# A Mamba and ternary-weight kernel on one core: partitions reordered to (state pair, channel, state), and its start and end rearranged

**Profiler page.** The page is one execution under the profiler, slowest core; times in us unless marked ns, Lnnn a source line. Parts: engine busy times, 40 slices in busy tenths (PEclk is TensorE's granted clock), DMA queues, the critical chain, the costliest instruction groups (busy, mean ns, idle before and its releaser), DMA issues. The chain is left out here.

```text
span 889.6 us, 9750 instructions
## 1 busy us (share of the span) xinstructions
PE 649.1 (73%) x2648; PEld 265.6 (30%) x2648; DVE 797.9 (90%) x819; ACT 689.5 (78%) x1150; POOL 790.6 (89%) x385
## 2 busy tenths in 40 slices
PE   8668786868777685868788685867788786567574
PEld 4323131323323131323333131323233231223223
DVE  2378999999799999999999999999999989999956
ACT  2497887986888887887888887987988787965604
POOL 0297999999998999999998999999998999999823
PEclk9979697978799898898989898999889797967697
DMA  2684746483675647384585547393675647385003
GB/s 64 129 233 95 168 71 123 98 182 79 126 185 104 131 96 147 80 167 116 123 188 98 119 107 153 80 180 105 127 162 102 128 97 146 82 177 175 24 0 95
DMA packets 79285, 108.09 MB, mean 122 GB/s; under 512 B 40832, under 2 KB 54144, under 8 KB 78976
## 3 DMA queue, kind: packets, MB, share of 16 engines
q1 hardware_dynamic: 79232, 107.48, 55.6%
HBM read 33.80 MB, written 6.55 MB: 45 GB/s over the span
## 5 line engine op out<-in xcount | busy, mean ns | idle before, releaser
L568 POOL TENSOR_TENSOR dbx<-step_rep,bc_rep 128x1024 f32<-128x1024 f32 x192 | 451.9, 2372 | 13.2 <-DMA step_rep<-step 11.2
L815 ACT ACTIVATE da_ps<-step_rep,neg_a 128x512 f32<-128x512 f32 x384 | 259.2, 700 | 73.1 <-DVE hs L1084 71.9
L578 POOL TENSOR_TENSOR ch<-hs,bc_rep 128x1024 f32<-128x1024 f32 x120 | 284.1, 2369 | 24.8 <-DVE hs L1084 17.5
L1084 DVE TENSOR_TENSOR_SCAN hs<-da_ps,dbx 128x512 f32<-128x512 f32 x192 | 220.7, 1202 | 22.7 <-ACT da_ps L815 14.8
L1084 DVE TENSOR_TENSOR_SCAN hs<-da_ps,carry,dbx 128x512 f32<-128x512 f32 x192 | 232.5, 1262 | 6.1 <-ACT da_ps L815 6.1
L1338 PE MATMUL y_ps<-ch,stack 128*32 128x512 f32 x1024 | 158.7, 695 | 86.5 <-POOL ch L578 45.8
L742 ACT ACTIVATE dbx_tok<-c_ps,b_cols 128x256 f32<-128x256 f32 x256 | 157.0, 716 | 22.9 <-PE c_ps L1390 18.1
L1329 PE MATMUL c_ps<-x_dbl,select 128*128 128x512 f32 x160 | 102.6, 728 | 35.2 <-DVE ch L995 30.4
L1285 PE MATMUL pre<-h_t,w_conv 128*128 128x512 f32 x248 | 119.5, 626 | 10.3 <-ACT xs L692 6.8
L995 DVE TENSOR_TENSOR ch<-hs,c_ps 128x2048 f32<-128x2048 f32 x56 | 126.5, 2259 | 0.0
L1402 PE MATMUL da_ps<-ident,dbx_tok 128*128 128x128 f32 x512 | 77.8, 287 | 35.1 <-DVE hs L1084 34.2
(11 more groups left out here) (179 smaller groups left out, 621.2 us busy)
## 6 DMA issues: line engine op xcount, KB each, us to landing
step_rep<-step SPq DMA_DIRECT2D x128, 512.0 KB, 8.9
bc_rep<-bc_rows SPq DMA_DIRECT2D x48, 512.0 KB, 4.7
h_res<-in_L_attn_hidden_states SPq DMA_DIRECT2D x4, 512.0 KB, 8.1
x_rows<-xn SPq DMA_DIRECT2D x7, 256.0 KB, 7.7
h_in<-in_L_attn_hidden_states SPq DMA_DIRECT2D x3, 512.0 KB, 8.3
xn_rows<-xhat SPq DMA_DIRECT2D x6, 256.0 KB, 2.0
bc_rep<-x_rows SPq DMA_DIRECT2D x1, 1536.0 KB, 13.0
step_rep<-xn_rows SPq DMA_DIRECT2D x1, 1536.0 KB, 6.7
```

Source lines behind the costliest of these rows:

```text
L568: nc.gpsimd.tensor_tensor(dbx[:, j % DBX_RING], dtx_rep[:, r], b_rep[:, s % 2, k, :].unsqueeze(1).to_broadcast([P, 2, CHUNK]), ALU.mult).t ...
L578: nc.gpsimd.tensor_tensor(ch[:, n % RING], hs[:, n % RING], c_rep[:, s % 2, k, :].unsqueeze(1).to_broadcast([P, 2, CHUNK]), ALU.mult).then ...
L815: nc.scalar.activation(bank, dt_rep[:, r, e, :], ACT.Exp, scale=neg_a[:, half_of(unit), 2 * (unit % 2) + e, g, k:k + 1]).then_inc(da_ready, 1)
L1084: nc.vector.tensor_tensor_scan(in_scan_order(hs[:, n % RING, e, :], s), in_scan_order(factor, s), in_scan_order(term, s), initial, ALU.mul ...
```

**Starting point.**

| what | value |
|---|---|
| time, median of 3 | 889.14 us |
| the profiled execution, time / span | 891.39 us / 889.6 us |
| busy: PE / DVE / ACT / POOL | 73% / 90% / 78% / 89% |
| dBx and C products on POOL (L568, L578) | 451.9 us, 284.1 us |
| decays on ACT (L815, both forms) | 259.2 us, 84.2 us |
| DMA queue 1 | 107.48 MB, 55.6% of 16 engines' span |
| step_rep<-step: issues, time to landing | 128, 8.9 us |
| bc_rep<-bc_rows: issues, time to landing | 48, 4.7 us |

**Task.**

```python
def mamba_dir(h, ...):
    x, z = split(h @ W_in.T)                       # 256 channels each
    x = silu(causal_conv4(x) + conv_b)
    dt, Bm, Cm = split(x @ Wx.T, [64, 16, 16])
    dt = softplus(dt @ Wdt.T + bdt)
    dA  = exp(dt[..., None] * -exp(A_log))         # per channel and state
    dBx = (dt * x)[..., None] * Bm[:, :, None, :]
    hc_t = dA_t * hc_{t-1} + dBx_t                 # scan over 1024 tokens
    y = (hc * Cm).sum(states) + x * D
    return (y * silu(z)) @ W_out.T
x = layernorm(h + mamba_fwd(h) + flip(mamba_rev(flip(h))))
xn = (x - mean) * rsqrt(var + 1e-3) * ln_gamma + ln_beta
beta = mean(abs(W)); w_q = clip(round(W / (beta + 1e-5)), -1, 1)
gamma = max(abs(xn))                               # over the whole tensor
xq = clip(xn * 128 / gamma, -128 + 1e-5, 128 - 1e-5)
out = layernorm(x + (xq @ w_q) * gamma * beta / 128)
```

**Change tried.** Within a tile the partitions are ordered (state pair, channel, state) and no longer (channel, state). The tile of token products gets the same order, so `scale_tokens` writes its 256 columns 8 bytes apart and no longer 16. The selecting and summing constants follow. A replication of rows becomes two transfers of 64 partitions each; the semaphores' counts follow. At the start the first SiLU and softplus read PSUM with their bias, the weights are transposed before the second half of the first convolution, and the first projection starts with one half. At the end the last units are summed before the first half of the output product; the maximum over partitions is taken by TensorE (a diagonal of the maxima times ones) and a reduction in place of GpSimd's all-reduce; and GpSimd clips six of the eight pieces, VectorE two. Waits that follow the new order are left out below.

```diff
 QUAD, BLOCK = 4, 32
+NEAR = 2
+FAR = QUAD // NEAR
...
         LAST_ORDER = (0, 1, 2, 3, 4, 5, 7, 6)
+        VECTOR_CLIPS, POOL_CLIPS = (0, 1), ((2, 3, 4, 5), (7, 6))
+        ones, one_each = h_t[:, 0:P], w_raw[:]
+        gamma, inverse, scale_out, scale, limit, minus_limit = (tiny[:, k:k + 1] for k in range(5, 11))
+        def clip(eng, j):
+            t = slice(j * CHUNK, (j + 1) * CHUNK)
+            return eng.tensor_scalar(xn_t[:, t], xn_t[:, t], limit, minus_limit, ALU.min, ALU.max)
...
                     rows = step[k:k + BLOCK, r // 2].rearrange("p c t -> p (c t)")
-                    sp.dma_start(step_rep[:, r, e].rearrange("p c t -> p (c t)"),
-                                 rows.unsqueeze(1).to_broadcast([BLOCK, QUAD, 2 * CHUNK])).then_inc(step_in[r], 16)
+                    for j in range(FAR):
+                        to = slice(BLOCK * NEAR * j, BLOCK * NEAR * (j + 1))
+                        sp.dma_start(step_rep[to, r, e].rearrange("p c t -> p (c t)"),
+                                     rows.unsqueeze(1).to_broadcast([BLOCK, NEAR, 2 * CHUNK])).then_inc(step_in[r], 16)
...
                     sp.wait_ge(ch_pool, pool_c(*before(b, s)))
-                rows = bc_rows[s, QUAD * k:QUAD * (k + 1)].rearrange("n c t -> n (c t)")
-                sp.dma_start(bc_rep[:, s % 2, k].rearrange("p c t -> p (c t)"),
-                             rows.unsqueeze(0).to_broadcast([BLOCK, QUAD, 2 * CHUNK])).then_inc(bc_in[s % 2][k], 16)
+                for j in range(FAR):
+                    to = slice(BLOCK * NEAR * j, BLOCK * NEAR * (j + 1))
+                    rows = bc_rows[s, QUAD * k + NEAR * j:QUAD * k + NEAR * (j + 1)].rearrange("n c t -> n (c t)")
+                    sp.dma_start(bc_rep[to, s % 2, k].rearrange("p c t -> p (c t)"),
+                                 rows.unsqueeze(0).to_broadcast([BLOCK, NEAR, 2 * CHUNK])).then_inc(bc_in[s % 2][k], 16)
...
             last_norms()
-            pool.wait_ge(max_ready, 2 * BATCH + 1)
-            nc.gpsimd.partition_all_reduce(tiny[:, 5:6], tiny[:, 4:5], P, REDUCE.max).then_inc(all_max, 1)
+            nc.gpsimd.memset(ones, 1.0).then_inc(ones_ready, 1)
+            pool.wait_ge(limits_ready, 1)
+            pool.wait_ge(xn_in, 16)
+            for j in POOL_CLIPS[0]:
+                clip(nc.gpsimd, j).then_inc(clipped_pool, 1)
             for c in range(len(LAST_PIECES)):
+                if c == 1:
+                    for j in POOL_CLIPS[1]:
+                        clip(nc.gpsimd, j).then_inc(clipped_pool, 1)
...
                     act.wait_ge(conv_ps, DT * (q + 1))
-                    bank = c_ps[:, 0, :] if zero else pre[:]
-                    nc.scalar.activation(xs[:, par, 1, :], bank, ACT.Silu, bias=conv_b[:, g, 1:2]).then_inc(conv_sb, 1)
-                    act.wait_ge(conv_sb, DT * q + 1)
+                    nc.scalar.activation(xs[:, par, 1, :], pre[:], ACT.Silu, bias=conv_b[:, g, 1:2]).then_inc(conv_sb, 1)
+                    act.wait_ge(conv_sb, DT * q)
...
                             act.wait_ge(dbx_ps, turned(*before_it, k))
-                    nc.scalar.activation(dbx_tok[k][:, 2 * f + t, :, i], c_ps[:, 1, t * INNER:(t + 1) * INNER], ACT.Identity,
+                    nc.scalar.activation(dbx_tok[k][:, 2 * f + t, :, i // NEAR, :, i % NEAR],
+                                         c_ps[:, 1, t * INNER:(t + 1) * INNER].rearrange("p (a d) -> p a d", d=BLOCK), ACT.Identity,
...
             act.wait_ge(conv_b_in, 16)
-            prepare(0, 0, "take conv0")
+            act.wait_ge(conv_ps, 1)
+            nc.scalar.activation(xs[:, 0, 0, :], pre[:], ACT.Silu, bias=conv_b[:, FWD, 0:1]).then_inc(conv_sb, 1)
             copy_ht(0, 1)
-            prepare(0, 0, "silu")
+            act.wait_ge(conv_ps, 2)
+            act.wait_ge(conv_sb, 1)
+            nc.scalar.activation(xs[:, 0, 1, :], c_ps[:, 0, :], ACT.Silu, bias=conv_b[:, FWD, 1:2]).then_inc(xs_ready, 1)
...
-            prepare(0, 0, "take u0")
-            act.wait_ge(u_taken, 1)
-            nc.scalar.activation(step[:, 0, 0, :], u[:, 0], ACT.Softplus).then_inc(first_dt, 1)
-            prepare(0, 0, "take u1")
-            act.wait_ge(u_taken, 2)
-            nc.scalar.activation(step[:, 1, 0, :], u[:, 1], ACT.Softplus).then_inc(dt_ready, 1)
+            for a in range(DT):
+                act.wait_ge(u_ps, a + 1)
+                nc.scalar.activation(step[:, a, 0, :], c_ps[:, 1, :] if a else pre[:], ACT.Softplus,
+                                     bias=bdt[:, FWD, a:a + 1]).then_inc(u_taken, 1)
...
             dve.wait_ge(ident_ready, 1)
-            nc.vector.tensor_reduce(stack[:], ident[:].rearrange("p (d i) -> p d i", i=QUAD), X, ALU.add).then_inc(select_ready, 1)
-            nc.vector.tensor_copy(select[:].rearrange("p k (d i) -> p k d i", i=QUAD),
-                                  ident[:, STATES:2 * STATES].rearrange("p (k i) -> p k i", i=QUAD).unsqueeze(2)
-                                  .to_broadcast([P, STATES // QUAD, BLOCK, QUAD])).then_inc(select_ready, 1)
-            nc.vector.tensor_copy(spread.rearrange("p j (d i) -> p (j d) i", i=QUAD),
-                                  ident[:].unsqueeze(2).to_broadcast([P, P, QUAD])).then_inc(select_ready, 1)
-            nc.vector.tensor_reduce(state_of[:], ident[:].rearrange("p (d i) -> p i d", i=QUAD), X, ALU.add)
+            nc.vector.tensor_reduce(stack[:], ident[:].rearrange("p (h d l) -> p d h l", h=FAR, l=NEAR), mybir.AxisListType.XY, ALU.add).then_inc(select_ready, 1)
+            nc.vector.tensor_copy(select[:].rearrange("p k (h d l) -> p (k h) d l", h=FAR, l=NEAR),
+                                  ident[:, STATES:2 * STATES].rearrange("p (k l) -> p k l", l=NEAR).unsqueeze(2)
+                                  .to_broadcast([P, STATES // NEAR, BLOCK, NEAR])).then_inc(select_ready, 1)
+            for h in range(FAR):
+                ins = nc.vector.tensor_copy(spread.rearrange("p j (h d l) -> p j h d l", h=FAR, l=NEAR)[:, :, h],
+                                            ident[:].rearrange("p (j d) -> p j d", d=BLOCK).unsqueeze(3)
+                                            .to_broadcast([P, TT, BLOCK, NEAR]))
+            ins.then_inc(select_ready, 1)
+            nc.vector.tensor_reduce(state_of[:].rearrange("p (h l) -> p h l", l=NEAR),
+                                    ident[:].rearrange("p (h d l) -> p h l d", h=FAR, l=NEAR), X, ALU.add)
...
             largest(BATCH - 1, 1)
-            gamma, inverse, scale_out, scale, limit, minus_limit = (tiny[:, k:k + 1] for k in range(5, 11))
             dve.wait_ge(max_ready, 2 * BATCH)
-            nc.vector.tensor_reduce(tiny[:, 4:5], part_max[:], X, ALU.max).then_inc(max_ready, 1)
-            def clip(c):
-                t = slice(c * CHUNK, (c + 1) * CHUNK)
-                nc.vector.tensor_scalar(xn_t[:, t], xn_t[:, t], limit, minus_limit, ALU.min, ALU.max).then_inc(clipped, 1)
+            chained(nc.vector.tensor_reduce(tiny[:, 4:5], part_max[:], X, ALU.max))
+            nc.vector.tensor_scalar(one_each, ident[:], tiny[:, 4:5], None, ALU.mult).then_inc(max_ready, 1)
             dve.wait_ge(all_max, 1)
+            chained(nc.vector.tensor_reduce(gamma, da_ps[:, 2, 0:P], X, ALU.max))
+            nc.vector.tensor_scalar(limit, gamma, (QB - QUANT_EPS) / QB, None, ALU.mult).then_inc(small_dve, 1)
+            nc.vector.tensor_scalar(minus_limit, gamma, -(QB - QUANT_EPS) / QB, None, ALU.mult).then_inc(limits_ready, 1)
             nc.vector.reciprocal(inverse, gamma).then_inc(small_dve, 1)
             nc.vector.tensor_scalar(scale_out, gamma, tiny[:, 2:3], 1.0 / QB, ALU.mult, ALU.mult).then_inc(small_dve, 1)
-            nc.vector.tensor_scalar(limit, gamma, (QB - QUANT_EPS) / QB, None, ALU.mult).then_inc(small_dve, 1)
             small[0] += 3
-            chained(nc.vector.tensor_scalar(minus_limit, gamma, -(QB - QUANT_EPS) / QB, None, ALU.mult))
+            dve.wait_ge(small_dve, small[0])
...
-            clip(LAST_ORDER[0])
+            dve.wait_ge(limits_ready, 1)
+            clip(nc.vector, VECTOR_CLIPS[0]).then_inc(clipped, 1)
...
-            for j in LAST_ORDER[1:]:
-                clip(j)
+            for j in VECTOR_CLIPS[1:]:
+                clip(nc.vector, j).then_inc(clipped, 1)
...
                 elif taps[0] == 0 and q:
-                    pe.wait_ge(conv_sb, DT * q + 1)
+                    pe.wait_ge(conv_sb, DT * q)
...
+            def make_first_x_dbl():
+                pe.wait_ge(weights_sb, 1)
+                pe.wait_ge(conv_sb, 1)
+                nc.tensor.matmul(pre[:], wx_half(FWD, 0), xs[:, 0, 0, :], start=True, stop=False)
+                pe.wait_ge(xs_ready, 1)
+                nc.tensor.matmul(pre[:], wx_half(FWD, 1), xs[:, 0, 1, :], start=False, stop=True).then_inc(x_dbl_ps, 1)
...
                 pe.wait_ge(scanned, 2 * UNITS * group + half - DA_BANKS + 1)
-                at = P * half_of(n) + BLOCK * (2 * (n % 2) + e)
+                at = QUAD * half_of(n) + 2 * (n % 2) + e
```

(60 more changed lines are left out.)

**Predicted.** The prediction took GpSimd to set the pace in the middle, VectorE close behind, and the end to be all on the path: 889.1 - 4 - 3 - 2 - 1 = 879.1 us, so 879 us, 871 to 886 in 8 of 10 cases.

**Outcome.** Faster: a run takes 1.0% less time than it did.

| | us |
|---|---|
| new kernel, median of 4 runs (877.15 to 882.20) | 879.64 |
| kernel before on the same chip, median of 4 (886.14 to 889.66) | 888.63 |
| ratio, 95% interval | 0.9897, 0.9871 to 0.9922 |
| the same in a second set: 879.92 against 887.99 | 0.9907, 0.9878 to 0.9937 |
| profiled execution of the new kernel, time / span | 877.15 / 875.2 |

The change is worth about 9 us.

The account below looks back on a forecast made before the run.

Parts of the forecast that it names:

- middle: Middle of the kernel: shorter ScalarE token products only close gaps of GpSimd, which sets the pace; 4 us won.
- maximum: End: 3.77 us of issue and 0.39 us of all-reduce become an estimated 1.2 us; 3 us won.
- clips: End: of VectorE's seven clips after the first, 3.19 us, one stays; GpSimd's small power operations queue; 2 us won.
- last units: End: summing them ahead of the output product takes up to its 0.89 us off the chain; 1 us won.
- bound of 10 to 20 us for the whole middle: Middle, 714 us: the very most won by closing GpSimd's gaps, if late decays make them.
- the two stretches that I named: Middle: two stretches of 102 us with GpSimd busy 96.60 and 101.72 us, so gaps of 0.3 to 5.4 us.
- The token product itself: ScalarE's 256 products of 716 ns: 100 to 200 ns less each, 25 to 50 us of ScalarE's time.
- my way to the other side (905 us): 15 later groups: doubled transfers land later, GpSimd waits 1.5 us a group, less 6 us at the end; slower: 0.07.
- Start: Start of the kernel: shorter softplus chain against one more issue ahead of the first replication; counted at 0.

**Why the prediction came out right, and where its reasoning did not.**

I forecast 879 us as the sum 889.1 - 4 (middle) - 3 (maximum) - 2 (clips) - 1 (last units); 879.6 us were measured, 0.9897 of the time before. The same terms came out as 5.3, 2.8, 1.4 and nothing. That the sum hit so closely is partly luck: the middle was too small by 1.3 us, and the three terms of the end were too large by 1.8 together. The main cause is the shorter write step of ScalarE's token product. With the old order put back and the new start and end kept, the kernel took 885.24 us against 879.92 for the new one on the same chip: the order is worth 5.3 of some 9 us (the intervals against the kernel before, 0.9943 to 0.9984 and 0.9878 to 0.9937, do not meet), and the end about 4 in the profiles.

- **The middle: the size was near, the reason was wrong.** I said that GpSimd sets the pace, because it was the busiest engine, and that ScalarE could only close its gaps. With 16.4 us of GpSimd's work left out, the scans from first to last took 803.9 us, as in the new kernel (803.2 and 805.6), and GpSimd idled for as long; the median fell by some 4 us (0.9854 of the time before against 0.9897), within the noise, where I had reckoned with 12 if GpSimd led. My bound of 10 to 20 us for the whole middle does not follow from the two stretches that I named, which give 2 to 38; GpSimd's idle time there was 19.0 us (714 less 695.0 busy). And the 4 us were a choice within it, not worked out from anything, so that they came near 5.3 is luck. VectorE was 739 us busy of 770, whether or not GpSimd had that work. The gain shows at VectorE: its waits for decays of ScalarE and for issue, from 60 to 830 us, were 32.4 us on average in four profiles with the old order and 27.2 us in six with the new one. That is as much as the 5.3 us: shorter token products on ScalarE bring the decays sooner that VectorE's scans wait for. That GpSimd looked fuller still (751 us) did not mean that it led. No run took work off VectorE, so that it leads is argued from its waits and not shown; how much of GpSimd's work would show if VectorE had none of these waits stays open too.
- **More off ScalarE does not go on paying.** The first 227 ns off each of 256 products brought 5.3 us. Half of the products' columns left out (490 to 372 ns) brought nothing that shows: 0.9898 of the time before against 0.9897 and 0.9907 for the whole, and VectorE's waits were 29.8 us, no fewer than 27.2. So what is left of these waits does not come from the length of the token products. The table loads (1.28 us each) and the norms that sit in ScalarE's queue ahead of decays are my guess; I did not test it.
- **The token product itself was under-estimated.** I gave 100 to 200 ns; it was 227 (716 to 489). With write steps of 16, 8 and 4 bytes the product took 716, 489 and 472 ns, so nearly all of the loss was gone at 8 bytes. The Trainium skill, "SBUF — State Buffer", section "Door 1: The DMA port swizzle", says that SBUF has lines of 16 bytes and that two accesses to a line hide the memory's latency; by that rule a step of 8 bytes, two elements a line, is as good as one of 4, and the trace agrees to within 17 ns.
- **The doubled transfers cost nothing.** They were my way to the other side (905 us). With the old order and two transfers the kernel took 884.77 us, with one 885.24; the smaller transfers landed after 5.5 us in place of 8.6, and from 60 to 830 us no wait for a transfer stands in the profiles of either.
- **Maximum: right.** From the end of the last piece's maximum to the first clip it was 4.88 us and became 2.11, 2.8 us won where I said 3.
- **Clips: 1.4 and not 2.** With all eight clips back on VectorE the stretch from the maximum to the first piece's statistics was 5.96 us and not 4.42, and the one behind it 19.05 us and not 19.21. VectorE's two clips took 841 ns each beside GpSimd's, 543 ns alone. But with the scaled weights made first, VectorE's one clip took 0.54 us in the midst of five of GpSimd's. The Trainium skill, "SBUF — State Buffer", section "Who interferes with whom", says that VectorE's tensor_scalar in a two-port mode and GpSimd exclude each other. The trace agrees that they can disturb each other; whether one waits for the whole instruction of the other, and why the one clip was spared, no run here shows.
- **Last units: 1 forecast, nothing won.** I took the first half of the output product, 1.05 us, for a delay that reordering removes. From the last scan to the statistics it was 6.4 us before and 6.6 after. The half product did leave its place ahead of the units' sum, and a gap of 0.84 us on TensorE closed. But TensorE's granted clock was 0.50 (1.2 GHz) there after the change and mostly 1.00 (2.4 GHz) before, and the residual product ahead of the sum took 2.00 us and not 1.51, so the sum started 3.48 us behind the last scan and not 3.27. I had no term for the clock. With the residual and the first half moved to where TensorE was idle the stretch took 4.95 us in a profile with the clock at 1.00, and 5.85 us in another where it fell to 0.50; in the time, the first gave 876.31 us (0.9855) and the repeat nothing (0.9890). How much of this is the order and how much the clock stays open.
- **Start: 0 forecast, 0 measured.** The first two profiles seemed to show 3.7 us won there. A second profile of the kernel before began its scans at 35.7 us and not 39.0, against 35.3 and 35.6 after the change: chance in the first convolution, not the edit.

**What to carry to other kernels.**

The busiest engine need not be the one that sets the pace: leave out some of its work and see whether the time follows, or the engine only idles. Where ScalarE writes f32 with a step of 16 bytes, try one of 8 (716 to 489 ns here), and look at the mean time of that one group before and after. When a product is moved on TensorE, compare the granted clock of the stretch in both profiles before the order is credited or blamed; and take a second profile of both kernels before a difference of 3 us in one stretch is explained.

**What the runs showed of the hardware.**

- ScalarE, 128x256 f32 from PSUM to SBUF with a scale by partition: 716 ns with a write step of 16 bytes, 489 with 8, 472 with 4.
- The first convolution of one and the same program, eight products of 128x512: 6.48 or 3.67 us. It was slow (5.45 to 6.48 us) in the three profiles where the first input came late, with TensorE idle 0.88 to 1.05 us before it, and fast in those with 0.38 to 0.68 us. The granted clock in the profile's rows was 1.00 (2.4 GHz) in both, so that row does not show it.
- Two products of 128x512 f32 with an identity: 2.00 us at a granted clock of 0.50 (1.2 GHz), 1.02 at 1.00 (2.4 GHz). From 4 us before the last scan's end to 2 us behind it the clock was 0.50 in all nine profiles with the new order at the end, and 1.00 from 4 to 2 us before its end in both of the kernel before.
- VectorE's clip of 128x512 f32 in SBUF: 543 ns alone, 841 ns while GpSimd did the same at 820 ns each; 0.54 us again, beside GpSimd's at 0.80 us each, where it started 0.76 us behind the first of them and not 0.19.
- A maximum over partitions by a diagonal product with ones on TensorE and a reduction took 2.1 us from maxima to the first clip, where with GpSimd's all-reduce it took 4.9 and 5.1 us: 0.39 us busy behind 3.77 us in which nothing shows in the profile.
- One replication in two transfers of 64 partitions was as good as one of 128 (884.77 and 885.24 us, old order); four of 32 with the order (state, channel) took 877.88 us beside 879.92 for two.
